# Loading x1 quarter by quarter between two graph attention layers, and moving eight converts behind the exponentials

### What does this kernel compute?

```python
N, F = 8192, 64                                       # adj is (N, N) int32
def layer(h, adj, W, a):
    Wh = h @ W
    e = leaky_relu((Wh @ a[:F])[:, None] + (Wh @ a[F:])[None, :], 0.2)
    attention = softmax(where(adj > 0, e, -9e15), axis=1)
    return elu(attention @ Wh)

x = x + layer(relu(layernorm(x)), adj, W0, a0)
x = x + layer(relu(layernorm(x)), adj, W1.T, a1)      # this x is x1
```

### What was edited?

- `FIRST`, the number of steps packed before the groups start, goes from 56 to 48. After that chunk n has packed 48 + 19n/5 steps before it instead of 56 + 15n/4, so the last step (511) falls to chunk 10 of the last group instead of chunk 9.
- The eight converts and packs of steps 24 to 31, which stood in the preparation between the maxima and the exponentials, go; the loop in `split` converts steps 24 to 47 instead of 32 to 55.
- The load of quarter q of x1 waits until 2(q + 1) of the last 16 steps are packed, instead of all 16.
- `CENTRED` goes from 9 to 10: quarters 0 to 2 are centred behind the masks of chunks 10 to 12 of the last group instead of 9 to 11. Squares and their sums follow one chunk later, and the variance comes after the last group.

```diff
@@ -51,7 +51,7 @@
     BIG = GTS[0]
     ALL = TILES * STEPS
     PACE = ALL // (LGROUPS[0] * CHUNKS[0])
-    FIRST = 56
+    FIRST = 48
     RING = 16
     LAG = 3
     HALVES_FROM = 16
@@ -72,15 +72,15 @@
     PROJ = (2, 4)
     FINISH = 6
     SLICES = ((0, 0), (0, 2), (2, 5), (5, 8))
-    CENTRED = 9
+    CENTRED = 10
     SQUARED = CENTRED + 2
-    assert PACE == 4 and FIRST == 56 and ALL >= 2 * RING
+    assert PACE == 4 and FIRST == 48 and ALL >= 2 * RING
     assert all(c % TOG == 0 and u == CPU * ct and BLOCK == ct * gt * P
                for c, u, ct, gt in zip(CHUNKS, UTS, CTS, GTS))
 
     def packed_before(n):
 
-        return min(ALL, FIRST + n * 15 // 4)
+        return min(ALL, FIRST + n * 19 // 5)
 
     def steps_at(n):
 
@@ -88,9 +88,7 @@
 
     def words_at(n):
 
-        if n < LAG:
-            return [FIRST // STEPS - 1] if n == LAG - 1 else []
-        return [s // STEPS for s in steps_at(n - LAG) if s % STEPS == STEPS - 1]
+        return [] if n < LAG else [s // STEPS for s in steps_at(n - LAG) if s % STEPS == STEPS - 1]
 
     def own_tiles(L, g, c):
 
@@ -387,8 +385,11 @@
                 sp.dma_start(acol[:, 1, k:k + 1], a1[k * F:(k + 1) * F].unsqueeze(1)).then_inc(const_in, 16)
 
             def load_x(L, q0, q1):
+
                 src = src_of[L].rearrange("(t p) f -> p t f", p=P)
                 for q in range(q0, q1):
+                    if L == 1:
+                        sp.wait_ge(packed, ALL + 2 * (q + 1))
                     sp.dma_start(xall[L][:, q * QT:(q + 1) * QT, :], src[:, q * QT:(q + 1) * QT, :]).then_inc(x_in[q], 16)
 
             def store_s(L):
@@ -459,7 +460,6 @@
                 sp.wait_ge(masks_ready, (g - 1) * CHUNKS[0])
                 load_row(0, g)
                 move(0, g - 2)
-            sp.wait_ge(packed, ALL + RING)
             when_unsafe(sp, 0, lambda: replace(0, 0, EARLY, 1))
             load_x(1, 0, EARLY)
             move(0, LGROUPS[0] - 2)
@@ -783,9 +783,6 @@
                 link(nc.vector.tensor_scalar(minus_d[:, :], sd[:, :, 1], -1.0, None, ALU.mult))
                 nc.vector.tensor_reduce(tops[:, 0:1], sd[:, :, 1], AX.X, ALU.max)
                 nc.vector.tensor_reduce(tops[:, 1:2], minus_d[:, :], AX.X, ALU.max).then_inc(dmax_part, 1)
-                if L == 0:
-                    for s in range(24, 32):
-                        convert(s)
                 nc.vector.tensor_scalar(steep_d[:, :], sd[:, :, 1], STEEP, None, ALU.mult)
                 if L == 0:
                     dve.wait_ge(tall_ready, 1)
@@ -828,7 +825,7 @@
                                                     dg[:, e, t].unsqueeze(2).to_broadcast((P, SB, F)),
                                                     ALU.mult).then_inc(scaled[e], 1)
                     if L == 0:
-                        for s in range(32 + 6 * i, 38 + 6 * i):
+                        for s in range(24 + 6 * i, 30 + 6 * i):
                             convert(s)
                     for k in range(2):
                         t = bass.ds((i * 2 + k) * SB, SB)
@@ -1134,8 +1131,6 @@
                                 centre(1, c - CENTRED)
                             elif 0 <= c - CENTRED - EARLY < EARLY:
                                 spread_of(1, c - CENTRED - EARLY)
-                            elif c == CENTRED + 2 * EARLY:
-                                variance(1, 0)
                     masks(L, g, c, between)
                     b0, b1 = SLICES[c % CPU]
                     over = c + CPU >= CHUNKS[L]
@@ -1178,6 +1173,7 @@
             prepare(0)
             for g in range(LGROUPS[0]):
                 group(0, g, g == 0, g == LGROUPS[0] - 1)
+            variance(1, 0)
             invert_std(1, 0)
             for step in range(5):
                 finish(0, LGROUPS[0] - 1, step)
@@ -1285,9 +1281,6 @@
                         pack(8 + b)
                 pe.wait_ge(wh_free, 2 + (L + 1) * GROUPS)
                 nc.tensor.transpose(psum[0:TILES, TURN[L], 0:P], sd[:, :, 0], ident[:, :]).then_inc(s_turn, 1)
-                if L == 0:
-                    for s in range(24, 32):
-                        pack(s)
                 for k in range(TILES // 8):
                     ins = nc.tensor.matmul(psum[:, PROJ[L] + 1, 0:8 * F], ones[:, :],
                                            wh[:, k * 8:(k + 1) * 8, :].rearrange("p t f -> p (t f)"),
@@ -1295,7 +1288,7 @@
                 ins.then_inc(whmean_mm, 1)
                 when_unsafe(pe, L, lambda: general(L))
                 if L == 0:
-                    for s in range(32, FIRST):
+                    for s in range(24, FIRST):
                         pack(s)
 
             def general(L):
```

### What does the profiler show before the change?

How to read it: one execution, slowest core, us unless ns; L and a number is a source line. 1 busy time by engine, 2 the same in 40 slices (tenths; PEclk the granted TensorE clock), 3 DMA queues, 4 the chain that set the end, 5 groups by cost and what they waited for, 6 DMA issues and landing times.

```text
span 1317.1 us, 47768 instructions
## 1 busy us (share of the span) xinstructions
PE 1133.8 (86%) x20810; PEld 1101.6 (84%) x20810; DVE 1210.8 (92%) x2207; ACT 1116.1 (85%) x1347; POOL 329.5 (25%) x520
## 2 busy tenths in 40 slices
PE   2729999989899899998996753999999999999997
PEld 2529999989898898998996632999899989999997
DVE  7699989989899998999997879989999999999997
ACT  2286998989989889898995647999999999999995
POOL 4445654545454443544430000000000000000000
PEclk9868999999999999999997985999999999999999
DMA  9999999999999999999995020000101010000001
GB/s 168 212 222 208 210 215 210 208 215 210 214 210 209 215 206 214 197 210 213 209 208 93 17 59 0 2 27 2 35 2 34 2 35 10 26 16 21 18 3 25
DMA packets 126832, 158.47 MB, mean 120 GB/s; under 512 B 58912, under 2 KB 59040, under 8 KB 126624
## 3 DMA queue, kind: packets, MB, share of 16 engines
q0 software_dynamic: 73728, 134.25, 54.8%
q1 hardware_dynamic: 52896, 21.11, 7.0%
HBM read 285.25 MB, written 4.26 MB: 220 GB/s over the span
## 4 chain that ended last, share of the span: by engine, by line
PE 37%; DVE 20%; DMA 16%; issue 14%; ACT 4%; POOL 1%; DVEq 0%; ACTq 0%; POOLq 0%
PE psum L1350 35%; DMA stream<-in_adj_dram 16%; DVE toggle L991 5%; DVE work L996 4%; DVE work L960 4%; DVE stream L729 2%; PE psum L1242 2%; ACT stream L594 2%; ACT toggle L577 2%; DVE toggle L973 1%; PE psum L1330 1%; POOL stream L671 1%; DVE work L827 1%; DVE parts_d L837 0%; DVE parts_g L837 0%
## 5 line engine op out<-in xcount | busy, mean ns | idle before, releaser
L577 ACT ACTIVATE toggle<-s_row,steep_d 128x1024 uint8<-128x1024 f32 x907 | 962.0, 1163 | 82.6 <-PE psum L1350 81.9
L1350 PE MATMUL psum<-parts_d,toggle 128*128 128x130 f16 x8192 | 971.3, 222 | 54.8 <-DVE work L996 54.1
L1350 PE MATMUL psum<-parts_g,work 128*128 128x130 f16 x8192 | 970.6, 221 | 0.0
L1350 PEld LDWEIGHTS psum<-parts_d,toggle 128*128 128x128 fp8e4 x8192 | 797.8, 98 | 61.4 <-DVE work L996 55.0
L1350 PEld LDWEIGHTS psum<-parts_g,work 128*128 128x128 fp8e4 x8192 | 805.4, 98 | 6.6 <-issue 1.9
L671 POOL DMA_DIRECT2D stream<-in_adj_dram x512 | 328.2, 660 | 340.2 <-PE psum L1242 319.0
L991 DVE TENSOR_TENSOR toggle<-work,toggle 128x1024 int32<-128x1024 int32 x256 | 311.7, 1218 | 16.4 <-ACT toggle L577 13.6
L996 DVE TENSOR_TENSOR work<-work,toggle 128x1024 int32<-128x1024 int32 x256 | 311.3, 1216 | 0.8
L729 DVE TENSOR_SCALAR stream<-stream 128x1024 bf16<-128x1024 bf16 x512 | 210.4, 425 | 39.7 <-DMA stream<-in_adj_dram 38.4
L960 DVE TENSOR_SCALAR work<-words 128x512 uint16<-128x512 uint16 (+2 forms) x640 | 198.7, 367 | 1.0 <-PE psum L1350 0.8
L1242 PE MATMUL psum<-pack_w,stream 128*128 128x8 bf16 x4096 | 128.7, 166 | 43.5 <-DVE stream L729 41.1
(11 more groups left out here) (134 smaller groups left out, 317.7 us busy)
## 6 DMA issues: line engine op xcount, KB each, us to landing
stream<-in_adj_dram POOLq DMA_DIRECT2D x512, 256.0 KB, 15.7
s_row<-s_scratch SPq DMA_DIRECT2D x16, 512.0 KB, 5.8
toggle<-in_x_dram SPq DMA_DIRECT2D x4, 512.0 KB, 7.0
x_tile<-in_x_dram SPq DMA_DIRECT2D x8, 256.0 KB, 17.6
x_scratch<-y_tile SPq DMA_DIRECT2D x8, 256.0 KB, 15.5
stream<-x_scratch SPq DMA_DIRECT2D x4, 512.0 KB, 5.4
stream<-x_scratch SPq DMA_DIRECT2D x8, 256.0 KB, 4.1
out_dram<-stream SPq DMA_DIRECT2D x7, 256.0 KB, 2.6
```

Of the source, the lines that this page charges most:

```text
L577: ins = nc.scalar.activation(tog[L][:, c % TOG, j, :], row, ACT.Relu, scale=STEEP, bias=steep_d[:, t:t + 1])
L1350: ins = nc.tensor.matmul(psum[:, bank, COLS[third]:COLS[third + 1]], mask.bitcast(FP8), parts[e][:, t, :, :].rearrange("p k h -> p (k h)") ...
```

### How long did it take before?

| what | value |
|---|---|
| time, median of 3 runs | 1324.39 us (1323.88 to 1324.44) |
| time of the profiled execution | 1318.93 us |
| span of its trace | 1317.1 us |
| VectorE busy | 1210.8 us (92%) |
| TensorE busy | 1133.8 us (86%) |
| ScalarE busy | 1116.1 us (85%) |
| adjacency loads | 512 x 256 KB as written, 134.25 MB, 15.7 us from issue to landing |
| x1 loads | 4 x 512 KB, 5.4 us from issue to landing |

### Faster or slower?

The edit hardly moved the run time (-0.29%).

| | before | changed |
|---|---|---|
| median of 20 runs each | 1323.51 us (1319.21 to 1325.41) | 1318.62 us (1315.11 to 1324.08) |
| ratio to before, 95% interval | 1 | 0.9971 (0.9958 to 0.9983) |
| span of the profiled execution | 1317.1 us | 1319.0 us |

The kernel became faster by 4.9 us by the medians, 3.8 us by the ratio. Nothing shows that the lower clock comes with the change: over the 20 timed runs of the changed kernel the granted clock has a mean of 0.952, over 15 timed runs of the kernel before 0.951. So the traces are compared up to the end of layer 0's work, and the times by the medians.

A forecast was written before the change was run, and what follows sets the result against it. Until about 700 us the adjacency stream's transfers (209 GB/s) bound the kernel, then a wait for x1. Terms -9.0, +0 to 3.5, +0 to 2 and -1.2 made 5 to 10 us less: 1317 us, range 1311 to 1322.

The forecast's parts named there:

- The wait of 9.0 us goes: End of layer 0: VectorE no longer stands still for x1's loads before centring the first quarter; -9.0 us.
- the last quarter's sum of squares: End of layer 0: this sum falls behind the last mask, under TensorE's last chunk; -1.2 us.
- x1 among the last stream loads delays the last convert by 0 to 3.5 us: End of the adjacency stream: three quarters of x1, 7.5 us of transfers, mix into its last loads; +0 to 3.5 us.
- The front costs 0 to 2 us, before the groups run: Front of layer 0: the ring is fuller later, so the stream may idle before the groups run; +0 to 2 us.
- Converts put off starve the stream: Rival, at the front: eight loads of 1.25 us lost, 10 us; with x1's delay about 1332 us; slower given 0.07.
- The rival's other half: End of the adjacency stream: x1 delays its end by the full 7.5 us; part of the about 1332 us case.
- The exponentials come forward by 0.6 us: Front of layer 0: the early converts only filled GpSimd's reduction time, so moving them brings the exponentials forward about 0.6 us.

### Why was the prediction right in sign and range, and where its sum was wrong?

The main cause of the outcome: the wait for x1 went and one sum moved behind layer 0's last mask, together worth about 10 us at that mask, and about half of it was given back because only 48 instead of 56 steps are packed when the groups begin, so that the adjacency stream, which bounds layer 0, ran dry from 104 to 112 us. With the new x1 loads and centring alone the kernel took 1313.24 us (0.9939 of before); with the whole change 1318.62 us (0.9971), in intervals that do not meet. Two mixes of the front, both with the new x1 loads, tell its parts from each other: 48 steps with the eight converts in their old place took 0.9967 of before, 56 steps with the converts late 0.9942. So going from 56 to 48 steps costs about 4 us wherever the converts stand, and moving the converts about 0.5 us, which these runs, with intervals of some 2 us to either side, do not tell from nothing.

- *The wait of 9.0 us goes.* Right. In the changed kernel VectorE goes from the last convert to the last mask in 30.0 us instead of 41.3 us. The 11.3 us are the wait (9.04), the last quarter's sum of squares, now behind the last mask (1.2, as forecast), and about 1 us of unpacking that now comes ahead of the last convert and is no gain. With x1 loaded late again, all else changed, VectorE waited 6.58 us for it and the time rose to 1.0031 of before.
- *x1 among the last stream loads delays the last convert by 0 to 3.5 us.* At its lower end: with the x1 part alone the last convert ended at 705.06 us against 704.66 us, and the cost is some 1.3 us at most if that execution's small lead in the stream is added. The term was built on all 7.5 us of x1's transfers going ahead of the stream's last loads. But GpSimd issues no load from 692 us on, and the DMA engines are partly idle: before, the DMA share was 0.81, 0.55 and 0.07 in the three stretches of 4 us from there. With x1 it was 0.90, 0.59 and 0.86: x1's queue moved only 0.35 MB before 700 us, when 0.15 MB of the stream was left, and 1.4 MB from then to 708 us.
- *The front costs 0 to 2 us, before the groups run.* This is the step that failed, in size and in place: the front cost about 5 us. Before the groups the stream did lose 2.0 us (0.41 MB from 60 to 98 us), as forecast, but that made no difference: with the eight converts back in place the stream did not lose it, and had moved the same 17.8 MB by 112 us. The loss that counts came just after the groups had begun: 1.26 MB, 6.0 us at 209 GB/s. VectorE was 5.0 us behind at the mask of chunk 9, and the last convert ended 6.55 us later, 1.5 us of which is the new order. The prediction put nothing on TensorE's pause in chunk 0, in which no slot is freed from 99.72 to 106.87 us. What keeps the stream going through it is the loads issued before it, and the change cut them from 74 to 66, by eight of 1.25 us.
- *Converts put off starve the stream* was the rival, at 10 us. It had the eight loads, but they cost 6 us and not 10, and it was not putting the converts off that cost them: with the eight converts back in their place and 48 steps kept, the time stayed at 0.9967 of before and the gap at 60 GB/s; with 56 steps and the converts late the gap was gone (210 GB/s) and the time 0.9942. The rival's other half, x1 delaying the end by 7.5 us, did not happen.
- *The exponentials come forward by 0.6 us.* Right: the first operation on the reduction's result starts at 58.49 instead of 59.12 us, and the first mask is ready 1.25 us earlier (100.13 instead of 101.38 us). No gain shows from it: with the eight converts back in front of them the time was the same.

So the sum at the last mask is -11.3 + 6.6 = -4.7 us, which the time shows as 3.8 to 4.9 us. That is the very end of the 5 to 10 us that were forecast, whose terms add up to 4.7 to 10.2 us: two terms were right, one was too small by 3 us or more. That the time, 1318.62 us, still fell within 1311 to 1322 us is in part luck: the front's overrun was about as large as what the sum had set aside for x1 and did not need.

### What carries over to other kernels?

When a stream bounds a stage, ask at each change of phase what it lives on: the loads already issued when the consumer pauses, against the length of the pause in which it frees no slot. Work put off "to shorten the way to the first result" can take from that reserve, and here the stream that ran dry once was still behind at its end (1.3 of 1.6 MB). A wait that VectorE meets only because a load is issued as one lump can be cut at its source, by waiting for the slots that the load needs and not for the whole ring; here that, with the centring one chunk later, was worth about 8 us of time.

### What was not expected of the hardware?

x1's loads took longer among the stream's (median 12.5 us from issue to landing, 5.4 us before) but delayed the stream's consumer little: with the x1 part alone the last convert came 0.4 to 1.3 us later. The two kinds come from different queues, q1 and q0. The Trainium skill, "DMA: Bandwidth & Descriptors", section "Queues, rings and completion order", says that each DMA engine goes round-robin between the queue rows that have work for it, packet by packet; the longer landing agrees with that, but does not show it.

GpSimd's first reduction over the partitions held its result back far longer than the second one. In the changed kernel, VectorE's timeline of layer 0 and of layer 1:

```profile
49.52 0.21 DVE L785 TENSOR_REDUCE tops<-minus_d 128x1 f32<-128x64 f32 x1
49.65 0.18 DVE L786 TENSOR_SCALAR steep_d<-sd 128x64 f32<-128x64 f32 x1
58.49 0.15 DVE L790 TENSOR_SCALAR shift<-top 128x1 f32<-128x1 f32 x1 [8.66 <-POOL top L675]
...
773.95 0.21 DVE L785 TENSOR_REDUCE tops<-minus_d 128x1 f32<-128x64 f32 x1
774.08 0.18 DVE L786 TENSOR_SCALAR steep_d<-sd 128x64 f32<-128x64 f32 x1
774.66 0.15 DVE L790 TENSOR_SCALAR shift<-top 128x1 f32<-128x1 f32 x1 [0.40 <-POOL top L675]
```

From the maxima to the use of the result it is 8.8 us the first time and 0.5 us the second. The eight early converts of the kernel before stood in these 8.8 us and delayed the use of the result by 0.6 us only. What fills the time was not tried.
